# Attention with 16 heads on Trainium2: two key tiles' values in one run, a third buffer of exponentials, maxima 6, 6, 4, and a later refinement of the reciprocal

## The chip, the cores and the metric

One Trainium2 chip, all 8 cores. The batch of 16 sequences is split by sequence: each core gets two and works alone. The metric is the device time in microseconds of the slowest core, lower is better.

## The reference, cut to what matters

```python
h = jnp.maximum(_layernorm(x, axis=-1), 0.0)       # x: (16, 512, 512) f32
q, k, v = heads(h @ Wq + bq), heads(h @ Wk + bk), heads(h @ Wv + bv)   # 16 heads of 32
scores = jnp.einsum('bhqd,bhkd->bhqk', q, k) * scale
scores = jnp.where(adj[:, None] == 0, -jnp.inf, scores)
attn = jax.nn.softmax(scores, axis=-1)
out = jnp.einsum('bhqk,bhkd->bhqd', attn, v)
x = x + out @ Wo + bo                               # all in f32
```

## The kernel before

Each core has two sequences (`b` = 0 and 1) of 512 tokens. The 16 heads of a sequence go in four groups of four (`g`), and a group of a sequence is a **unit**, `u = 4*b + g`, so there are units 0 to 7. The 512 keys of a unit are four key tiles of 128 (`s` = 0 to 3). The work of a unit runs in four **slots**, one for each `s`.

In slot `s`, TensorE makes the scores of the four heads of key tile `s`, transposed (128 keys by 512 queries, with the mask and minus the row's maximum added by extra rows). ScalarE turns each into an exponential, into the buffer `probs[:, s % 2, j]`: two buffers, each with the four heads of one key tile. The values of a key tile (`values`, L1111) are four matmuls of 128x32 weights, one per head, each into its own 32 output partitions of one PSUM bank; so TensorE works there in four column tiles beside each other. They are accumulated over the four key tiles. The denominators: GpSimd adds the exponentials of the key tiles into `prob_sum` (`add_tiles`, L549 and L556; VectorE adds the last tile of head 3, L855), and TensorE sums them over the partitions with ones (`sums`, L1120), again in column tiles, at the end of slot 0 of the next unit.

Everything else is woven into the slots by `steps_of` and the table `WORK`. While unit `u` runs, TensorE also makes, for the row maxima of unit `u+1`, 16 products of queries by keys (`maximum`, L1051); each goes to one of three banks (`MAX_BANKS`), VectorE adds the mask and takes the maximum (L809). `MAX_SHARE` says how many of the 16 stand in each slot: 5, 7, 4, 0. In slot 3 the item `m` turns the maxima (L1024); ScalarE and VectorE split them in high and low parts (L636, L826), and SP sends them as two rows into the stack of the next unit (L435). The first score of unit `u+1` waits for these rows. Items `q` (slot 0) and `k` (slot 1) project the queries and keys of unit `u+2` in three parts of four matmuls (L993); ScalarE makes the high part (L628), VectorE the low part (L819), and SP then issues 12 DMAs (L426) that copy both into the stack. The first maximum product of the next unit waits for these. SP issues in the order of its program: the 12 of `k` come ahead of the two rows of `m`.

Other items: `h` transposes the next sequence's rows, `v` and `w` project values (units 3 and 4), `b` transposes the mask (unit 3), `o` is an output projection (units 5 and 6). Items take two PSUM banks in turn; item number `k` waits until item `k-2` has been emptied. Item `d` (last of slot 0) is the bank of the sums: ScalarE makes the reciprocal as exp(-ln) in slot 1 (L643, L703), VectorE refines it by a Newton step (`refine`, L841 and L845) that also empties the bank. So the second item after `d` waits for `refine`: in units 1 and 3 an item of slot 1 (`h`, `b`), in units 4 and 6 the first item of slot 2 (`v`, `o`), in units 2 and 5 only the `m` of slot 3.

The value run of a key tile stands one slot late on TensorE, after the last of the four scores:

```python
if what == (LAST_VALUES_AFTER[s] if last and g == G - 1 else VALUES_AFTER):
    if s > 0:
        values(b, g, s - 1)
    elif u > 0:
        values(b if g > 0 else b - 1, (g - 1) % 4, T - 1)
```

So there is a lone run in slots 1, 2 and 3, and that of key tile 3 stands in slot 0 of the next unit, right before `sums`. At some starts of a unit TensorE runs small products that only keep it busy (`keep_warm`, L1039); ahead of units 6 and 7 these wait for all but the last of the exponentials of the unit before (`WARM_ROWS`). Unit 7 has no maxima, and its denominators come from TensorE alone.

## Time and profile before

| | |
|---|---|
| median of 3 runs | 257.44 us (257.11 to 259.18) |
| profiled execution, its own time | 258.4 us |
| its span, slowest core (4) | 256.6 us |
| spans of the eight cores | 253.7 to 256.6 us |
| granted TensorE clock | 1.000 (one core 0.999) |
| TensorE busy | 239.0 us (93%) |
| VectorE, ScalarE, GpSimd busy | 168.2, 149.1, 138.3 us |

The span is from the first to the last instruction of the slowest core; the execution's own time has 1.8 us around it. Busy time of TensorE counts pipelined matmuls from start to end, so it overstates how full it is.

### The profile page before, as it was taken

The numbers are of one execution on the slowest core, as the hardware profiler recorded it, in microseconds if no ns is written. First come the engines' busy times: TensorE is split into PE (matmuls) and PEld (weight loads), VectorE is DVE, ScalarE is ACT, GpSimd is POOL, SyncE is SP. The second block draws the span as 40 slices with busy tenths as digits, with TensorE's granted clock in tenths as the row PEclk, the third lists the DMA queues.
The fourth block names the chain that finished last, engine by engine and source line by source line (L and its number), as shares of the span: only waits on it lengthen the run. The fifth ranks groups of instructions, "written<-read, shape, count | busy, mean of one in ns | idle before, by whom it ended". The sixth has DMA issues, their size and how long they took to land.

```text
span 256.6 us, 4123 instructions; the slowest of 8 cores (253.7 to 256.6 us)
## 1 busy us (share of the span) xinstructions
PE 239.0 (93%) x1322; PEld 147.5 (57%) x1337; DVE 168.2 (66%) x381; ACT 149.1 (58%) x262; POOL 138.3 (54%) x110
## 2 busy tenths in 40 slices
PE   7579999989899989988999999999999999989994
PEld 7468877764356545634556656656635466534473
DVE  1785693368687946779775075906797769578444
ACT  1455214666368646856886779476955374776630
POOL 4236600737834990599276906773598356963200
PEclk9999999999999999999999999999999999999999
DMA  6991889513700474064007300468237101110004
GB/s 150 301 315 63 203 194 239 150 73 82 167 0 3 107 167 141 3 142 105 1 3 169 80 0 3 103 147 228 100 71 178 43 0 41 45 43 0 0 3 163
DMA packets 15133, 25.84 MB, mean 101 GB/s; under 512 B 2428, under 2 KB 2696, under 8 KB 15112
## 3 DMA queue, kind: packets, MB, share of 16 engines
q1 hardware_dynamic: 15024, 25.55, 38.5%
q8 instruction: 11, 0.18, 0.3%
q14 instruction: 10, 0.08, 0.1%
q10 hardware_dynamic: 88, 0.02, 0.1%
HBM read 10.75 MB, written 2.10 MB: 50 GB/s over the span
## 4 chain that ended last, share of the span: by engine, by line
PE 58%; DVE 12%; ACT 10%; issue 8%; DMA 5%; SPq 3%; POOL 1%; ACTq 0%; DVEq 0%; POOLq 0%
PE work L993 19%; PE score L1086 8%; PE max L1051 7%; PE value L1111 7%; ACT probs L687 4%; DVE max L809 3%; PE score L993 3%; DMA stacks<-top_lo 3%; PE score L1085 3%; SPq L426 3%; PE work L1120 2%; DMA x_sb<-in_x_dram 2%; PE max L1105 2%; DVE h_lo L823 1%; DVE work L841 1%
## 5 line engine op out<-in xcount | busy, mean ns | idle before, releaser
L809 DVE CUSTOM_DVE_ANT_0 max<-max,mask_q 128x512 f32<-128x512 f32 x128 | 86.8, 709 | 38.4 <-PE max L1051 37.7
L687 ACT ACTIVATE probs<-score 128x512 f32<-128x512 f32 x123 | 70.4, 596 | 48.9 <-PE score L1086 44.9
L556 POOL TENSOR_TENSOR prob_sum<-prob_sum,probs 128x512 f32<-128x512 f32 x49 | 63.1, 1317 | 9.9 <-ACT probs L687 9.6
L1086 PE MATMUL score<-stacks 98*128 98x512 f32 x123 | 61.3, 514 | 1.4 <-DVE score L874 0.7
L549 POOL TENSOR_TENSOR prob_sum<-probs 128x512 f32<-128x512 f32 x28 | 35.8, 1298 | 34.6 <-ACT recip L643 27.0
L1051 PE MATMUL max<-stacks 96*128 96x512 f32 x128 | 51.7, 418 | 1.6 <-DVE top L809 0.9
L1051 PEld LDWEIGHTS max<-stacks 96*128 96x128 f32 x128 | 24.0, 189 | 20.0 <-DVE top L809 9.1
L1111 PE MATMUL value<-probs,v_sb 128*32 128x512 f32 x256 | 34.0, 603 | 0.0
L1086 PEld LDWEIGHTS score<-stacks 98*128 98x128 f32 x123 | 24.0, 195 | 5.7 <-issue 1.7
L693 ACT CAST score<-mask_k 128x512 f32<-128x512 bf16 x40 | 23.6, 590 | 1.9
L1085 PE MATMUL score<-mask_k,identb 128*128 128x512 bf16 x59 | 22.9, 388 | 1.7 <-ACT probs L687 1.4
L1085 PEld LDWEIGHTS score<-mask_k,identb 128*128 128x128 bf16 x74 | 7.2, 97 | 22.9 <-issue 12.0
L809 DVE DVE_READ_ACCUMULATOR2_ANT top<- 128x1 f32 x128 | 18.0, 141 | 0.0
L628 ACT ACTIVATE parts<-work,bias_cols 128x512 fp32r<-128x512 f32 x14 | 9.6, 688 | 10.3 <-PE work L993 10.2
L532 POOL TENSOR_TENSOR attn_lo<-attn,attn_hi 128x512 fp32r<-128x512 f32 x4 | 5.3, 1329 | 16.9 <-ACT attn_hi L711 16.9
L563 POOL TENSOR_TENSOR wo_lo<-res,wo_hi 128x2048 fp32r<-128x2048 f32 x1 | 4.6, 4574 | 16.8 <-ACT wo_hi L618 16.8
L1111 PEld LDWEIGHTS value<-probs,v_sb 128*32 128x32 f32 x256 | 5.4, 108 | 12.5 <-issue 11.5
L526 POOL TENSOR_TENSOR attn<-attn,newton 128x512 f32<-128x512 f32 x7 | 10.0, 1433 | 4.4 <-DVE newton L845 4.4
L819 DVE SCALAR_TENSOR_TENSOR parts<-work,bias_cols,parts 128x512 fp32r<-128x512 f32 x14 | 10.4, 746 | 2.8 <-ACT parts L628 2.8
L639 ACT COPY v_sb<-work 128x512 f32<-128x512 f32 x7 | 4.1, 586 | 12.2 <-PE work L993 12.2
L826 DVE SCALAR_TENSOR_TENSOR top_lo<-work,top_hi 16x128 fp32r<-16x128 f32 x7 | 2.0, 279 | 13.6 <-ACT top_hi L636 13.6
L1039 PE MATMUL value<-identb 128*128 128x128 bf16 x122 | 8.7, 238 | 1.9 <-POOL identf L509 1.9
(151 smaller groups left out, 382.1 us busy)
## 6 DMA issues: line engine op xcount, KB each, us to landing
stacks<-parts SPq DMA_DIRECT2D x84, 128.0 KB, 2.4
x_sb<-in_x_dram SPq DMA_DIRECT2D x12, 256.0 KB, 5.5
stacks<-attn_hi SPq DMA_DIRECT2D x12, 128.0 KB, 6.6
probs<-in_L_gnn_Wq_dram SPq DMA_DIRECT2D x2, 512.0 KB, 7.9
probs<-in_L_gnn_Wk_dram SPq DMA_DIRECT2D x2, 512.0 KB, 9.9
res<-in_adj_dram SPq DMA_DIRECT2D x4, 256.0 KB, 9.5
prob_sum<-in_L_gnn_Wv_dram SPq DMA_DIRECT2D x1, 1024.0 KB, 12.9
res<-in_L_gnn_Wo_dram SPq DMA_DIRECT2D x1, 1024.0 KB, 8.4
```

The costliest lines, as they stand in the source:

```text
L526: pool.tensor_tensor(attn[:, g % 2, :], attn[:, g % 2, :], newton[:, :], ALU.mult).then_inc(attn_scaled, 1)
L549: pool.tensor_tensor(prob_sum[:, j, :], probs[:, 0, j, :], probs[:, 1, j, :], ALU.add).then_inc(add_done, 1)
L556: pool.tensor_tensor(prob_sum[:, j, :], prob_sum[:, j, :], probs[:, s % 2, j, :], ALU.add).then_inc(add_done, 1)
L687: act.activation(probs[:, s % 2, j, :], score_bank_of(u, s, j)[:, :], ACT.Exp, scale=SCALE).then_inc(exp_done, 1)
L693: act.copy(score_bank[j % 2][:, :], mask_k[:, s, :]).then_inc(score_seeded, 1)
L809: dve.tensor_tensor_reduce(scores[:, :], scores[:, :], mask_q[:, t, :], 1.0, NEG_MAX, ALU.add, ALU.max, top[:, j * T + t:j * T + t + 1]).t ...
L819: dve.scalar_tensor_tensor(lo[kind], bank_[:, :], bias[kind][:, nth:nth + 1], hi[kind], ALU.add, ALU.subtract).then_inc(split_ready, 1)
L993: mm = pe.matmul(to[:, :], lhs, rhs, start=(n == 0), stop=(n == len(pairs) - 1))
L1051: pe.matmul(max_bank_of(phase, g, n)[:, :], q_stack[0:3 * DH, slot, j, t * P:(t + 1) * P], k_stack[0:3 * DH, slot, j, :], start=True, stop ...
L1085: pe.matmul(to[:, :], identb[:, :], mask_k[:, s, :], start=True, stop=False)
L1086: pe.matmul(to[:, :], k_stack[0:3 * DH + 2, slot, j, s * P:(s + 1) * P], q_stack[0:3 * DH + 2, slot, j, :], start=False, stop=True, skip_g ...
L1111: mm = pe.matmul(value_bank[DH * j:DH * (j + 1), :], v_sb[:, s, h * DH:(h + 1) * DH], probs[:, s % 2, j, :], start=(s == 0), stop=(s == T ...
```

## The change

Six edits. (1) In units 1 to 6 ("paired") the values of key tiles 0 and 1 run together in slot 2, after the last score (in unit 3 after the first score and its maximum product), and those of key tiles 2 and 3 run together in slot 0 of the next unit. Slots 1 and 3 have none. (2) For this the exponentials of units 1 to 6 go round three buffers: the two of before and a third that lies in `res` (units 1 to 3) or `x_sb` (units 4 to 6); the waits of ScalarE, of GpSimd and of SP's loads follow. (3) The value run comes after the maximum product that follows its score, not before. (4) `MAX_SHARE` is 6, 6, 4, 0. (5) `refine` moves on VectorE from the third maximum of slot 1 to the start of slot 2, but stays in slot 1 in units 1 and 3. (6) As `x_sb` is in use until unit 6 is done, the second sequence's residual is loaded in unit 7, and GpSimd adds the output bias to it, in place of VectorE.

```diff
-MAX_SHARE = [5, 7, 4, 0]
-MAX_FIRST = [0, 5, 12, 16]
+MAX_SHARE = [6, 6, 4, 0]
+MAX_FIRST = [0, 6, 12, 16]
...
+        def paired(u):
+            return 0 < u < B * G - 1
+        def slot_of(u, s):
+            return "0x1"[(u * T + s - T) % 3] if paired(u) else "01"[s % 2]
+        def exps(u, s, j):
+            slot = slot_of(u, s)
+            if slot == "x":
+                return (res if u < G else x_sb)[:, j, :]
+            return probs[:, int(slot), j, :]
...
                             sp.wait_ge(mask_ready, T)
+                            sp.wait_ge(value_done, (G - 1) * T + (T - 1))
+                            sp.wait_ge(add_done, (G - 1) * ADDS + 2 * HG)
                             load_residual(b - 1)
-                        if (g, s) == (1, 0) and last:
-                            sp.wait_ge(mask_ready, B * T)
+                        if (g, s) == (3, 0) and last:
+                            sp.wait_ge(value_done, (B * G - 2) * T + (T - 1))
+                            sp.wait_ge(add_done, (B * G - 2) * ADDS + 2 * HG)
                             load_residual(b)
...
+            last_residual_bias(LAST_RESIDUAL_BIAS[0])
             normalise(B * G - 2, G - 2)
             attention_lo(B * G - 2, G - 2)
+            last_residual_bias(LAST_RESIDUAL_BIAS[1])
...
+            def refine_slot(b, g, refine_at):
+                if (b, g) == (B - 1, G - 1):
+                    return 2, refine_at
+                return (1, refine_at) if len(slot_items(b, g, 1)) > 1 else (2, 0)
...
-                            if s == (2 if last and g == 3 else 1) and number == refine_at and u > 0:
+                            if (s, number) == refine_slot(b, g, refine_at) and u > 0:
                                 refine(u - 1, work_bank(b, g, 0, slot_items(b, g, 0)[-1][0]))
...
+                            if paired(u) and s == 2 and ahead == (0 if any(it[1] == "w" for it in items) else VALUES_AFTER):
+                                for done in (0, 1):
+                                    values(b, g, done)
+                            if ahead == (LAST_VALUES_AFTER[s] if last and g == G - 1 else VALUES_AFTER):
+                                if s > 0 and not paired(u):
+                                    values(b, g, s - 1)
+                                if s == 0 and u > 0:
+                                    for done in (T - 2, T - 1) if paired(u - 1) else (T - 1,):
+                                        values(b if g > 0 else b - 1, (g - 1) % 4, done)
```

## Rows read from the trace of the kernel before

**Rows 1.** The page's busy time and share of the span, TensorE.

```profile
PE 239.0 (93%) x1322; PEld 147.5 (57%) x1337; DVE 168.2 (66%) x381; ACT 149.1 (58%) x262; POOL 138.3 (54%) x110
```

**Rows 2.** TensorE in time order (start us, us), unit 2, slot 1: around a lone run.

```profile
103.98 0.40 PE L1051 MATMUL max<-stacks 96*128 96x512 f32 x1
...
106.77 0.40 PE L1086 MATMUL score<-stacks 98*128 98x512 f32 x1
107.10 1.06 PE L1111 MATMUL value<-probs,v_sb 128*32 128x512 f32 x8
108.10 0.88 PE L1051 MATMUL max<-stacks 96*128 96x512 f32 x2
```

**Rows 3.** TensorE in time order, unit 2, slots 0 and 1: values, then sums.

```profile
99.80 1.06 PE L1111 MATMUL value<-probs,v_sb 128*32 128x512 f32 x8
100.69 1.04 PE L1120 MATMUL work<-prob_sum,ones 128*32 128x512 f32 x8
101.66 0.39 PE L1085 MATMUL score<-mask_k,identb 128*128 128x512 bf16 x1
```

**Rows 4.** TensorE in time order, unit 2's slots 2 and 3 to unit 3.

```profile
112.00 1.06 PE L1111 MATMUL value<-probs,v_sb 128*32 128x512 f32 x8
...
114.59 0.27 PE L1024 MATMUL work<-identf,top 128*16 128x128 f32 x1 [0.63 <-DVE top L809]
...
116.61 1.06 PE L1111 MATMUL value<-probs,v_sb 128*32 128x512 f32 x8
...
119.31 0.47 PE L1051 MATMUL max<-stacks 96*128 96x512 f32 x1 [0.51 <-DMA stacks<-parts]
120.01 0.39 PE L1085 MATMUL score<-mask_k,identb 128*128 128x512 bf16 x1 [0.23 <-DMA stacks<-top_lo]
```

**Rows 5.** VectorE in time order, unit 2, slot 1.

```profile
104.57 0.70 DVE L809 CUSTOM_DVE_ANT_0 max<-max,mask_q 128x512 f32<-128x512 f32 x1 [0.40 <-PE max L1051]
...
106.34 0.70 DVE L841 SCALAR_TENSOR_TENSOR work<-work,recip 128x512 f32<-128x512 f32 x1 [1.02 <-ACT recip L703]
107.08 0.69 DVE L845 SCALAR_TENSOR_TENSOR newton<-work,recip 128x512 f32<-128x512 f32 x1
...
108.94 0.74 DVE L819 SCALAR_TENSOR_TENSOR parts<-work,bias_cols,parts 128x512 fp32r<-128x512 f32 x1
```

**Rows 6.** SP's queue in time order, unit 2: DMA issues.

```profile
109.71 7.72 SPq L426 DMA_DIRECT2D stacks<-parts  x12
117.48 0.60 SPq L435 DMA_DIRECT2D stacks<-top_hi  x1
118.12 0.59 SPq L435 DMA_DIRECT2D stacks<-top_lo  x1
```

**Rows 7.** TensorE in time order, from unit 3 to unit 4.

```profile
145.57 0.62 PE L1021 MATMUL work<-identb,mask_q 128*128 128x128 bf16 x8
146.66 1.20 PE L993 MATMUL work<-h_hi,wq_hi 128*128 128x512 f32 x4 [0.46 <-ACT mask_k L648]
```

**Rows 8.** TensorE in time order, unit 4.

```profile
158.73 0.40 PE L1086 MATMUL score<-stacks 98*128 98x512 f32 x1
...
163.28 1.09 PE L993 MATMUL work<-wv_hi,h_hi 128*128 128x512 f32 x4
```

**Rows 9.** TensorE in time order, units 6 and 7.

```profile
217.72 1.07 PE L1111 MATMUL value<-probs,v_sb 128*32 128x512 f32 x8
...
224.07 0.84 PE L1039 MATMUL score<-identb 128*128 128x128 bf16 x12
224.78 0.58 PE L1086 MATMUL score<-stacks 98*128 98x512 f32 x1
...
227.93 0.50 PE L1086 MATMUL score<-stacks 98*128 98x512 f32 x1 [0.68 <-DVE score L874]
```

**Rows 10.** VectorE in time order, end of unit 6: the output bias.

```profile
221.11 3.24 DVE L929 TENSOR_TENSOR x_sb<-x_sb,bo_all 128x512 f32<-128x512 f32 x2
```

**Rows 11.** TensorE in time order, in the prologue: its longest idle time.

```profile
9.39 1.11 PE L1016 MATMUL work<-identf,x_sb 128*128 128x128 f32 x8 [2.56 <-DVE x_sb L790]
```

More of the change, by code:

```diff
@@ L91 @@
 RESIDUAL_BIAS = {(1, 1): (0, 1), (1, 3): (2, 3)}
-LAST_RESIDUAL_BIAS = {(2, 3): (0, 1), (3, 3): (2, 3)}
+LAST_RESIDUAL_BIAS = ((0, 1), (2, 3))
 LAST_SEEDED_FROM = 2
@@ L382, in build_kernel, with held_before @@
         last_banks = max_bank[1:] + [last_work_bank, bank_number(B - 1, len(of_batch[B - 1]) + 1)]
+        def paired(u):
[7 more added lines that the diff above has]
+            return probs[:, int(slot), j, :]
+        def held_before(u, s):
+            mine = (slot_of(u, s), slot_of(u, s) == "x" and u < G)
+            held = [(v, r) for v, r in itertools.product(range(B * G), range(T))
+                    if (v, r) < (u, s) and (slot_of(v, r), slot_of(v, r) == "x" and v < G) == mine]
+            return held[-1] if held else None
         def residual(b):
@@ L597, in _, with last_residual_bias @@
                             add_tiles(b, g, s, None if last else b + 1)
+            def last_residual_bias(tiles):
+                pool.wait_ge(last_res_in, T * DMA)
+                pool.wait_ge(bo_in, DMA)
+                for t in tiles:
+                    pool.tensor_tensor(x_sb[:, t, :], x_sb[:, t, :], bo_all[:, :], ALU.add).then_inc(last_res_ready, 1)
+            last_residual_bias(LAST_RESIDUAL_BIAS[0])
             normalise(B * G - 2, G - 2)
             attention_lo(B * G - 2, G - 2)
+            last_residual_bias(LAST_RESIDUAL_BIAS[1])
         @block.scalar
@@ L677, in exponential @@
                 u = b * G + g
+                held = held_before(u, s)
                 if j == 0:
-                    wait(act, value_done, u * T + (s - 1))
-                if s == 1 and j in VECTOR_ADDS:
-                    wait(act, vector_add_done, (u - 1) * len(VECTOR_ADDS) + VECTOR_ADDS.index(j) + 1)
-                elif u < B * G - 1 or s < 2:
-                    wait(act, add_done, u * ADDS + {0: 5 + j - ADDS, 1: 9 + j - ADDS, 2: j + 1, 3: j + 1}[s])
+                    if held is not None:
+                        act.wait_ge(value_done, held[0] * T + held[1] + 1)
+                    elif slot_of(u, s) == "x" and u < G:
+                        act.wait_ge(w_split["o"], 1)
+                    elif slot_of(u, s) == "x":
+                        act.wait_ge(mask_ready, B * T)
+                if held is not None and held[1] == T - 1 and j in VECTOR_ADDS:
+                    act.wait_ge(vector_add_done, held[0] * len(VECTOR_ADDS) + VECTOR_ADDS.index(j) + 1)
+                elif held is not None and held[0] < B * G - 1:
+                    act.wait_ge(add_done, held[0] * ADDS + j + {0: 1, 1: 1, 2: 5, 3: 9}[held[1]])
                 act.wait_ge(score_full, u * SCORES + (s * HG + j + 1))
-                act.activation(probs[:, s % 2, j, :], score_bank_of(u, s, j)[:, :], ACT.Exp,
+                act.activation(exps(u, s, j), score_bank_of(u, s, j)[:, :], ACT.Exp,
                                scale=SCALE).then_inc(exp_done, 1)
@@ L924, in aside @@
                         dve.tensor_tensor(res[:, t, :], res[:, t, :], bo_all[:, :], ALU.add).then_inc(res_ready, 1)
-                if last and (g, s) in LAST_RESIDUAL_BIAS:
-                    dve.wait_ge(last_res_in, T * DMA)
-                    for t in LAST_RESIDUAL_BIAS[g, s]:
-                        dve.tensor_tensor(x_sb[:, t, :], x_sb[:, t, :], bo_all[:, :], ALU.add).then_inc(last_res_ready, 1)
                 if not last:
@@ L1231, in _ @@
                         items = slot_items(b, g, s)
-                        for step, what in steps_of(items, s, MASKED_LATER[b * G + g]):
+                        steps = steps_of(items, s, MASKED_LATER[b * G + g])
+                        for number, (step, what) in enumerate(steps):
                             if step == "score":
                                 score(b, g, s, what, stack_slot(phase, g))
-                                if what == (LAST_VALUES_AFTER[s] if last and g == G - 1 else VALUES_AFTER):
-                                    if s > 0:
-                                        values(b, g, s - 1)
-                                    elif u > 0:
-                                        values(b if g > 0 else b - 1, (g - 1) % 4, T - 1)
+                            ahead = what if step == "score" else None
+                            if step == "max" and not (last and g == 3):
+                                maximum(u + 1, phase, g + 1, what)
+                                ahead = steps[number - 1][1] if steps[number - 1][0] == "score" else None
+                            elif (steps + [(None, None)])[number + 1][0] == "max" and not (last and g == 3):
+                                ahead = None
+                            if paired(u) and s == 2 and ahead == (0 if any(it[1] == "w" for it in items) else VALUES_AFTER):
[7 more added lines that the diff above has]
+                                        values(b if g > 0 else b - 1, (g - 1) % 4, done)
                             if step == "part":
@@ L1245, in _ @@
                                 run_item(b, g, s, n, kind, nth, part)
-                            if step == "max" and not (last and g == 3):
-                                maximum(u + 1, phase, g + 1, what)
                         if s == 0 and u > 0:
```

15 lines of the change are left out of this document (8 added, 7 removed).

## Prediction

> **What bounds the kernel now.** I read the busy times first. TensorE is at 93% and no other engine is near it [rows 1], at full clock, so what lengthens or shortens TensorE's own stream counts, as long as it is the stream that is waited for. Then I read TensorE in time order, unit by unit, and asked at each unit's start what ended last. There the units differ. Into unit 3 TensorE stands 0.51 us for the stack's DMAs and 0.23 us for the rows of the maxima [rows 4]. These are late because SP is issuing: its 12 stack DMAs take 7.72 us and the two rows only follow, the second issued at 118.12, 1.89 us before the score [rows 4, 6]. The 12 start when VectorE has made the low part of `k`, which ends at 109.68, behind a refinement that itself stood 1.02 us for the reciprocal [rows 5]. So unit 2, once its slot 1 has begun, is bound by ScalarE's reciprocal, VectorE and SP; TensorE has slack of 0.63 + 0.51 + 0.23 us and more. Units 0 and 1 end the same way. Units 3, 4 and 6 end with TensorE's stream (unit 3 with 0.46 us for ScalarE's mask copy [rows 7]). Slot 0 is everywhere TensorE alone: it has no idle time there from unit 1 on.
>
> **What a run costs.** A lone run: the score before it starts at 106.77 and would let the next product in after 0.23 us (the pitch of full-width products), at 107.00; the product after the run starts at 108.10. That is 1.10 us [rows 2], and where another 512-column f32 product follows, that one takes 0.10 us longer. Values followed by sums: the second group starts 0.89 us after the first and the pair ends 1.86 us after its start [rows 3]. So a group that joins a run costs 0.88 us, and each join saves 0.22 us, or 0.32 us with the slow product. There are 12 joins (two in each of units 1 to 6): 12 x 0.32 = 3.8 us at most, if nothing new waits. The Trainium skill, page "TensorEngine Tiling (Array Packing)", section "Tiling Modes", says that changing the tiling mode drains the engine. The rows show such a cost; by that rule alone the change would win the 3.8 us, which is the first rival below.
>
> **Slot 0.** It gets the values of key tile 2 of the unit before, +0.88 us, and a sixth maximum product, +0.23 us, both into a stretch with no idle time: +1.11 us in units 2 to 6. Unit 1 gets the product alone, +0.23. In unit 0 the product falls in an idle 0.8 us ahead of slot 1's first score: 0.
>
> **From slot 1 to the next unit's first score.** TensorE's own work falls by 0.32 (join in slot 2), 1.20 (the lone run of slot 3 with its slow product) and 0.23 (one product less): 1.75 us. What ends last afterwards is worked out for each unit.
>
> Unit 1: `refine` stays in slot 1, so the chain reciprocal, refinement, two maxima, low part of `k`, 12 issues, rows is the same, and the next unit starts at the same distance: 0. TensorE merely idles longer.
>
> Unit 2: `refine` is out of the way. The last product ahead of `k`'s low part starts one pitch before the score at 106.77, at 106.54; VectorE follows a product by 0.59 us (103.98 to 104.57 [rows 2, 5]), takes 0.65 to 0.75 us over it, and the low part starts at 107.88 in place of 108.94. SP and the rows move by the same 1.06 us [rows 6]. TensorE is there earlier. -1.06.
>
> Unit 3: `refine` stays; item `b` in slot 1 waits for it now that no value run stands ahead (about 0.65 us of new idle). Up to slot 3 the stream gains 0.25 us. The next `q` waits for ScalarE: values copy, two exponentials, mask copy. This chain starts when the last `w` part ends and does not care that the value run before the `b`s is gone. `q` starts about 0.47 us earlier than 146.66 [rows 7]. -0.47.
>
> Unit 4: here the moved `refine` has a victim. Item `v` in slot 2 takes the bank of the sums and waits for it. `k`'s successor is at 158.73 [rows 8]. VectorE: last but one maximum of the slot from 159.55, low part, last maximum, each 0.65 to 0.75, then two refinement steps, 1.43 us together [rows 5]: done at about 163.1. TensorE would be at `v` at 161.6, so it waits some 1.5 us and starts it at 163.15, against 163.28 before [rows 8]: what the missing run of slot 1 gave is given back. The run of two then costs 0.88 more than the lone one did, and slot 3 gives 1.20. -0.13 + 0.88 - 1.20 = about -0.4; the rows (second issued at 172.0) are in time by some 0.4 us. I take -0.37.
>
> Unit 5: no item in slot 2, so `refine` holds up only VectorE: it delays the last product by 1.0 us, which swallows most of the join and of the shorter slot 1. The stream gains 0.54 up to the last scores, and the keep-warm products then wait for exponentials in place of standing behind a value run: -1.0. SP's rows (low part of `k` 1.15 us earlier) are ready before.
>
> Unit 6: as unit 4, with an `o` in the place of `v`: again a wait of about 1.5 us for `refine`, then +0.88. The run starts about where that at 217.72 stood and ends 0.8 us later. Slot 3's missing run can't be used: the keep-warm products at 224.07 [rows 9] wait for the third exponential of key tile 3, which is 0.8 us later (to 224.37), and unit 7 starts at 225.08, not 224.78. +0.30.
>
> Unit 7: two groups in place of one in slot 0, +0.88, but the 0.68 us for VectorE's mask copy [rows 9] goes, since VectorE no longer adds the output bias (3.24 us, GpSimd beside it, [rows 10]) right before, and the slow product goes with it. -0.05. The residual's load and four GpSimd adds lie in unit 7, where GpSimd is idle most of the time; the last consumer is more than 10 us later. If they slid behind the normalisation there, it would cost at most their 5 to 7 us on GpSimd less that slack: nothing. The third buffer costs no instruction; its waits are for values and sums two slots older than before. The wait of 0.28 us for exponentials in slot 3 of unit 2 goes too, under SP's cover. SP's new waits (for a value run of unit 3, of unit 6) have nothing urgent behind them.
>
> **The sum.** Units 0 to 7: 0, +0.23, +0.05, +0.64, +0.74, +0.11, +1.41, -0.05 = +3.1 us. The profiled execution, 258.4 us (256.6 of span and 1.8 around it), would take 261.5; the median of the runs is 1.0 us lower, so 257.44 + 3.1 = 260.5.
>
> **Rivals.** (A) The joins pay in full and slot 3's hole is filled: -3.8 us, and -0.6 for the wait for the last maximum: 253.3 us. For it speaks that TensorE is busiest by far; against it that a run in slot 3 stands where rows and masks are awaited anyway [rows 4, 7], and that slot 0 has no such cover. 0.12. (B) Moving values is as I say, but VectorE gets to `refine` in time (or its wait costs little), so `v` and `o` are not held: units 4 and 6 give 1.3 us each. +3.1 - 2.6 = +0.5: 257.9 us. It needs VectorE 1.3 us ahead of my walk in slot 1. In front of it are three operations that each stand in the trace at 0.65 us or more; for it only that VectorE's idle second for the reciprocal [rows 5] is gone. 0.28, including mixes with the units' slack used better. (C) The forecast, slower: TensorE's work moves from covered places to slot 0, and `refine` holds two items. It decides as soon as slot 0's +1.11 x 5 exceeds what the ends of units give back (2.6 us here). 0.50. (D) TensorE idles in larger pieces (1 to 2 us at `v`, `o` and the unit's ends) and its clock falls to 1.2 GHz for a while; one such stretch that doubles 3 us of work costs 3 us: 263.5. Early on TensorE idles for 2.56 us and the granted clock stays at 1.000 [rows 11], which speaks against. The Trainium skill, page "TensorE: Matmul & The Clock Gate", section "Why this matters for your kernels", warns that idle gaps between bursts of matmuls bring the engine back to the lower clock; by that rule D gains weight with each wait I add, by this trace the gaps stay within what the clock has borne. 0.05. (E) The change does not act as written: the third buffer's waits keep ScalarE back, so exponentials come late in slot 0 and slot 1, 0.3 us a unit on top of B: 259.5. Nothing in the waits speaks for it. 0.05.
>
> **Numbers.** 260.5 us; a measurement here tells about 1% (2.6 us) from no change, so the bounds are 254.9 and 260.0. The forecast's own range is 259.2 to 262.0 (the walk's ends are good to 0.3 us in five units). The range takes in B and reaches toward A: 256.0 to 262.3. Faster by over 1%: 0.13 (A and a little). Slower by over 1%: D and two thirds to three quarters of C and some of E: 0.47. Within 1%: 0.40.
>
> **What would show it.** In TensorE's order after: slots 1 and 3 without a value run; slot 0 about 7.2 us long from unit 2 on (6.1 to 6.2 before); waits at the `v` of unit 4 and the `o` of unit 6 named after the refinement or VectorE, over 1 us each; a wait of 0.7 us at `b` in unit 3; idle time ahead of units 2 and 3 grown to 1 us or more, named after the stack's DMAs; the 12 issues of unit 2 1.06 us nearer to slot 1. I am wrong if unit 4 or 6 is shorter than before, if slot 0 has grown by clearly less than 1.1 us, or if the clock is below 1.

## The result, and the profile after

The changed kernel takes 265.64 us (median of 4 runs, 265.24 to 266.23); the kernel before, timed beside it, 258.31 (257.11 to 259.63). The ratio is 1.0294 (95% interval 1.0259 to 1.0330): slower by 2.9%, where I had forecast 1.2% slower, and outside my range. At times a whole die runs some per cent longer at a lower granted clock, and the ratios leave such executions out (of the changed kernels below only one, the 262.72 us of experiment 4).

The page of the kernel after has the same busy time for TensorE as [rows 1], in a span of 263.8 us instead of 256.6. So the 7.2 us are time in which it stood, and some of its busy time ran at a lower clock, as the rows below show.

```profile
span 263.8 us, 4136 instructions; the slowest of 8 cores (258.9 to 263.8 us)
PE 239.0 (91%) x1337; PEld 150.8 (57%) x1337; DVE 165.9 (63%) x377; ACT 148.4 (56%) x262; POOL 141.6 (54%) x114
```

The view of the cores (span, mean granted clock) shows something that before no core had by more than 0.001: seven of eight cores are below full clock, and the one that is not is also the fastest. (In other executions a core of the kernel before is at 0.99 too, but seldom: 9 of 104 beside experiment 1. Of the kernel after it is 27 of 32 in four executions.)

```profile
core 3: 263.2 us, clock 0.985
...
core 5: 258.9 us, clock 1.000
core 6: 263.8 us, clock 0.991
```

**Unit by unit.** I compared the first score of each unit on the slowest core of either profile (4 before, 6 after). Units 0 to 6 changed by -0.5, +0.1, -0.1, **+5.4**, +0.5, +0.1 and +1.4 us; the walk had 0, +0.2, +0.1, **+0.6**, +0.7, +0.1 and +1.4. Unit 7 to the end changed by +0.1. So one unit carries the miss. TensorE in time order there (core 6; start, us; idle time before it in brackets):

```profile
119.12 0.47 PE L1093 MATMUL max<-stacks 96*128 96x512 f32 x1 [1.12 <-DMA stacks<-parts]
119.79 0.39 PE L1127 MATMUL score<-mask_k,identb 128*128 128x512 bf16 x1 [0.20 <-DMA stacks<-top_lo]
...
121.20 1.10 PE L1035 MATMUL work<-h_lo,wq_hi 128*128 128x512 f32 x4
124.69 0.50 PE L1093 MATMUL max<-stacks 96*128 96x512 f32 x1 [2.39 <-DVE top L849]
125.02 1.21 PE L1035 MATMUL work<-h_hi,wq_lo 128*128 128x512 f32 x4
126.03 0.63 PE L1128 MATMUL score<-stacks 98*128 98x512 f32 x1
...
127.87 1.73 PE L1153 MATMUL value<-probs,v_sb 128*32 128x512 f32 x8
```

The first two lines answer to the last two of [rows 4]: the unit begins where it did, with more idle time ahead of it (1.12 for 0.51), as forecast. Then TensorE stands 2.39 us for VectorE, in a place where the walk had nothing, and afterwards a score takes 0.63 us in place of 0.40 and the first value run 1.73 in place of 1.06. The windows say why (us; busy time and count of each engine; then granted clock, DMA share, GB/s):

```profile
122.00:125.00 3.00, 0.61 (x3) 0.30 (x2) 2.78 (x7) 0.87 (x2) 0.37 (x1) 1.00 0.00 0
125.00:128.00 3.00, 3.00 (x13) 1.89 (x15) 2.87 (x10) 1.57 (x3) 0.00 (x0) 0.64 0.00 0
128.00:131.00 3.00, 3.00 (x24) 0.63 (x22) 1.30 (x4) 1.43 (x3) 1.28 (x1) 0.79 0.00 0
```

With a granted clock of 0.64 and 0.79, at most 3 x 0.36 + 3 x 0.21 = 1.7 us of full-speed work is lost. With the 2.39 us that is 4.1 of the 4.7 us by which the unit exceeds the walk.

**What VectorE was doing.** Its timeline (first fence) and GpSimd's (second), same core:

```profile
115.95 0.28 DVE L866 SCALAR_TENSOR_TENSOR top_lo<-work,top_hi 16x128 fp32r<-16x128 f32 x1 [1.90 <-ACT top_hi L670]
116.16 7.50 DVE L839 TENSOR_SCALAR mask_q<-x_sb 128x512 bf16<-128x512 int32 x4
123.88 0.70 DVE L849 CUSTOM_DVE_ANT_0 max<-max,mask_q 128x512 f32<-128x512 f32 x1 [0.22 <-DVE mask_q L839]
```

```profile
116.14 3.74 POOL L581 TENSOR_TENSOR prob_sum<-prob_sum,res 128x512 f32<-128x512 f32 x3
119.84 1.29 POOL L557 TENSOR_TENSOR attn_lo<-attn,attn_hi 128x512 fp32r<-128x512 f32 x1
121.08 1.29 POOL L551 TENSOR_TENSOR attn<-attn,newton 128x512 f32<-128x512 f32 x1
```

`convert_mask` turns the second sequence's mask into bf16 at the end of unit 2, four instructions on VectorE; unit 3's maxima queue behind them. GpSimd adds at the same time. The view by tile gives each conversion's least, median and longest time in ns. After, core 6, in the prologue without GpSimd beside it and in unit 2:

```profile
L839 DVE TENSOR_SCALAR mask_q<-res x4: 417/419/421, 22.5 to 23.5; 128x512 bf16<-128x512 int32 x4
L839 DVE TENSOR_SCALAR mask_q<-x_sb x4: 412/412/6496, 116.2 to 123.2; 128x512 bf16<-128x512 int32 x4
```

After, core 5 (full clock), and before, core 4:

```profile
L839 DVE TENSOR_SCALAR mask_q<-x_sb x4: 1496/1500/1535, 114.5 to 118.8; 128x512 bf16<-128x512 int32 x4
```

```profile
L799 DVE TENSOR_SCALAR mask_q<-x_sb x4: 1328/1497/1500, 115.4 to 119.5; 128x512 bf16<-128x512 int32 x4
```

A conversion takes 0.42 us alone. Before, on all cores, and after on core 5, the two engines took turns: each conversion 1.3 to 1.5 us, 5.6 to 5.8 in all. After, on seven cores, one conversion took 6.5 us and ended only when five GpSimd instructions, back to back, were through; the other three then took 0.41 each. VectorE's first maximum of unit 3 begins 4.1 us after TensorE's first score there (123.88 and 119.79), where before it was 1.2 (121.21 and 120.01). The Trainium skill, page "SBUF — State Buffer", section "SBUF: two separate sides", says that the port pair of VectorE and GpSimd is an exclusive lock held for a whole instruction. The rows fit such a lock, though none shows which port the conversion uses; by them the loser can also lose several times in a row.

### The profile page after: what moved, and what is told of

Read it like the earlier page. It is cut to its first block, busy times and chain, and to the rows that moved or that the text cites. A ratio compares the mean times of both kernels' runs of the same rounds, so it can differ in the third digit from the quotient of the medians.

```text
span 263.8 us, 4136 instructions; the slowest of 8 cores (258.9 to 263.8 us)
## 1 busy us (share of the span) xinstructions
PE 239.0 (91%) x1337; PEld 150.8 (57%) x1337; DVE 165.9 (63%) x377; ACT 148.4 (56%) x262; POOL 141.6 (54%) x114
## 4 chain that ended last, share of the span: by engine, by line
PE 69%; DVE 9%; DMA 7%; ACT 7%; SPq 4%; issue 3%; ACTq 0%; DVEq 0%
PE work L1035 22%; PE value L1153 10%; PE max L1093 9%; PE score L1128 8%; PE score L1127 5%; DMA probs<-in_L_gnn_Wq_dram 3%; PE score L1035 3%; DMA stacks<-top_lo 3%; DVE mask_q L839 3%; SPq L448 3%; PE work L1162 2%; ACT probs L727 2%; DVE max L849 2%; PE max L1147 2%; DVE work L881 1%
## 5 line engine op out<-in xcount | busy, mean ns | idle before, releaser
L727 ACT ACTIVATE probs<-score 128x512 f32<-128x512 f32 x91 | 52.3, 595 | 36.6 <-PE score L1128 34.4
L1128 PE MATMUL score<-stacks 98*128 98x512 f32 x123 | 62.0, 517 | 0.0
L1093 PE MATMUL max<-stacks 96*128 96x512 f32 x128 | 51.0, 408 | 6.5 <-DVE top L849 3.8
L581 POOL TENSOR_TENSOR prob_sum<-prob_sum,probs 128x512 f32<-128x512 f32 x35 | 44.0, 1278 | 5.8 <-ACT probs L727 5.5
L1093 PEld LDWEIGHTS max<-stacks 96*128 96x128 f32 x128 | 24.5, 192 | 14.8 <-DVE top L849 6.6
L1127 PE MATMUL score<-mask_k,identb 128*128 128x512 bf16 x74 | 28.7, 388 | 3.8 <-ACT probs L727 1.4
L574 POOL TENSOR_TENSOR prob_sum<-probs 128x512 f32<-128x512 f32 x12 | 15.2, 1286 | 18.8 <-ACT recip L677 10.9
L1153 PE MATMUL value<-probs,v_sb 128*32 128x512 f32 x192 | 25.2, 613 | 0.0
L727 ACT ACTIVATE x_sb<-score 128x512 f32<-128x512 f32 x16 | 9.1, 594 | 10.1 <-PE score L1128 10.1
L727 ACT ACTIVATE res<-score 128x512 f32<-128x512 f32 x16 | 9.2, 596 | 9.1 <-PE score L1128 7.4
```

Of the source, the lines that this page charges most:

```text
L574: pool.tensor_tensor(prob_sum[:, j, :], exps(u, 0, j), exps(u, 1, j), ALU.add).then_inc(add_done, 1)
L581: pool.tensor_tensor(prob_sum[:, j, :], prob_sum[:, j, :], exps(u, s, j), ALU.add).then_inc(add_done, 1)
L727: act.activation(exps(u, s, j), score_bank_of(u, s, j)[:, :], ACT.Exp, scale=SCALE).then_inc(exp_done, 1)
L1093: pe.matmul(max_bank_of(phase, g, n)[:, :], q_stack[0:3 * DH, slot, j, t * P:(t + 1) * P], k_stack[0:3 * DH, slot, j, :], start=True, stop ...
L1127: pe.matmul(to[:, :], identb[:, :], mask_k[:, s, :], start=True, stop=False)
L1128: pe.matmul(to[:, :], k_stack[0:3 * DH + 2, slot, j, s * P:(s + 1) * P], q_stack[0:3 * DH + 2, slot, j, :], start=False, stop=True, skip_g ...
```

## The experiments

Ratios are to the kernel before, measured beside each kernel, with 95% intervals. The **wait** is one line for GpSimd, ahead of its adds for key tile 3 in unit 2.

**1. The wait.**

```diff
 for s in range(1, 4):
+    if (b, g, s) == (0, 2, 3):
+        pool.wait_ge(mask_ready, 2 * T)
     if not (last and g == 3):
         add_tiles(b, g, s, None if last else b + 1)
```

> The changed kernel, and GpSimd waits for the second sequence's mask conversion ahead of its adds of unit 2's key tile 3, so that VectorE finds GpSimd idle. Theory W (GpSimd's unbroken adds keep VectorE off the conversion for 7.5 us; unit 4's maxima are late; TensorE idles 2.4 us and its clock then falls): the four conversions take about 1.7 us in all plus at most 1.3 us of waiting, TensorE has no wait over 0.5 us for VectorE's maxima in unit 3's slot 0, every core's clock is 1.000 there, and the time is what the walk ahead gave for everything else: 260 to 262 us, ratio 1.009 to 1.015. Rival (the conversion is a bystander, the five extra micro-seconds of unit 3 are the longer slot 0 and its waits): within 1 us of the changed kernel, ratio 1.025 or more.

Measured 261.58 us (261.04 to 262.01), ratio 1.0099 (1.0065 to 1.0133). Core 4's conversions, and what unit 3 became:

```profile
L841 DVE TENSOR_SCALAR mask_q<-x_sb x4: 405/406/410, 113.9 to 114.9; 128x512 bf16<-128x512 int32 x4
```

```profile
117.54 0.39 PE L1129 MATMUL score<-mask_k,identb 128*128 128x512 bf16 x1 [0.23 <-DMA stacks<-top_lo]
...
145.32 1.19 PE L1037 MATMUL work<-h_hi,wq_hi 128*128 128x512 f32 x4 [1.08 <-ACT mask_k L684]
...
146.59 0.39 PE L1129 MATMUL score<-mask_k,identb 128*128 128x512 bf16 x1
```

Unit 3 takes 146.59 - 117.54 = 29.05 us against 27.92 before: +1.1, where the walk had +0.6. So the starvation and its consequences cost 1.0294 - 1.0099 = 0.0195, 5.0 us, and what is left is +2.6 us, near the forecast's +3.1. At the start of unit 3 every core is at full clock, as expected. But three of the eight cores fall below it elsewhere: core 1 right behind the 1.14 us of waiting at `v` of unit 4 (granted clock 0.50 in the next 3 us), core 3 behind the 1.44 us at `o` of unit 6 (0.59), core 5 behind 1.25 us ahead of unit 0 (0.69). The first two are waits that rival D named.

**2. The same wait in the kernel before.**

> The kernel before with only the wait: GpSimd's adds for key tile 3 in unit 2 stand behind VectorE's mask conversion. Theory: before, the conversion took 5.6 us interleaved with the adds on every core, and only one maximum product or two of unit 3 waited for it, behind SP's rows; done alone it takes 1.7 us and the adds start that much later. The unit's start is bound by SP, so nothing moves: 256.8 to 258.8, ratio 0.995 to 1.003. Rival (the wait itself is a gain of about 4 us wherever it is put, and the gain in the kernel after had nothing to do with starvation): 253.5, ratio 0.985. Other rival: the adds 1.7 us later hold the sums of unit 3's slot 0 and cost 0.5 to 1 us.

Measured 258.63 us (257.26 to 260.12), ratio 1.0006 (0.9971 to 1.0041). The wait is worth nothing by itself; it repairs what the change broke.

**3. Work for TensorE while VectorE is starved.** The kernel after, with 44 keep-warm products ahead of unit 3's fourth maximum product:

```diff
+if (u, n) == (4, 3):
+    number = item_number(0, 3, 0, 1)[0]
+    wait_bank(0, number)
+    keep_warm(bank_number(0, number), 44)
 wait(pe, max_done, u * MAXIMA + (n + 1 - MAX_BANKS))
```

> The changed kernel, and TensorE runs 44 small products (about 2.5 us) into the idle work bank ahead of unit 4's fourth maximum product, where it idled for 2.4 us. Nothing else moves. If the fall of the clock costs by itself, the idle time of 2.4 us stays (filled), the granted clock stays at 1.000 and 2 to 3.5 us come off: ratio 1.016 to 1.022. If the low clock was hidden behind waits: within 1 us of the changed kernel, ratio 1.026 to 1.031.

Measured 267.69 us (266.87 to 270.71), ratio 1.0357 (1.0274 to 1.0439): a miss. In the profiled execution the clock did stay up behind the filled gap (six cores at 1.000, two at 0.994 and 0.997; in the other three executions 7 of 24 cores were lower), so there the fall follows the idle time. But units 6 and 7 show new waits of about 1 us for the rows of the maxima on core 1; with a third one they make 2.2 us, against 0.7 in the kernel after. In unit 6 the score stands 2.6 us behind the end of the second row's issue instead of 1.8; why the transfer took longer I did not find. The clock's share of the 5.0 us is not measured by this run.

**4. Lone runs again, everything else of the change kept.** Each value run at its old place; no wait.

```diff
-if paired(u) and s == 2 and ahead == (0 if any(it[1] == "w" for it in items) else VALUES_AFTER):
-    for done in (0, 1):
-        values(b, g, done)
 if ahead == (LAST_VALUES_AFTER[s] if last and g == G - 1 else VALUES_AFTER):
-    if s > 0 and not paired(u):
+    if s > 0:
         values(b, g, s - 1)
     if s == 0 and u > 0:
-        for done in (T - 2, T - 1) if paired(u - 1) else (T - 1,):
+        for done in (T - 1,):
```

> The changed kernel with the value runs back where they were, one key tile at a time and one slot late, after the maximum product; three buffers, 6, 6, 4 and the later refinement stay. If moving the runs is what makes slot 0 0.88 us longer in units 2 to 6 and what takes the cover from the item that waits for the refinement, slot 0 is 6.3 to 6.5 us long, the waits at the items of units 4 and 6 fall under 0.6 us, and the time is 257 to 260 us if the mask conversion is not starved (ratio 0.995 to 1.008) and 3 to 4 us more if it is. Rival (the runs are neutral, only the refinement and the mask conversion cost): 1.02 or more.

Measured 258.50 us (256.91 to 262.72), ratio 0.9984 (0.9950 to 1.0019). It hides two kinds of core: four (0, 1, 2, 5) with spans of 255.1 to 256.3 us below full clock, four with 250.1 to 252.2 at 1.000.

```profile
core 0: 256.3 us, clock 0.993
...
core 3: 251.4 us, clock 1.000
...
core 7: 250.1 us, clock 1.000
```

Core 0 is starved (first fence), core 3 took turns (second), with one program and within one execution:

```profile
L839 DVE TENSOR_SCALAR mask_q<-x_sb x4: 414/414/7350, 113.4 to 121.3; 128x512 bf16<-128x512 int32 x4
```

```profile
L839 DVE TENSOR_SCALAR mask_q<-x_sb x4: 1156/1497/1501, 111.9 to 115.8; 128x512 bf16<-128x512 int32 x4
```

So the starvation doesn't come from the joined runs, and the cores without it were already 3.6 us faster than before (medians of their spans, 251.4 and 255.05).

**5. The wait and lone runs.**

> The kernel after with two edits: every value run alone again and at its old place (a slot behind its exponentials, key tile 3 in the next slot 0), and GpSimd waiting for VectorE's mask conversion ahead of its adds for key tile 3 in unit 2. The third buffer, the 6/6/4 spread, the late refinement and the moved bias stay. Theory (the starved conversion and the joined runs are two separate losses, the rest is a gain): all eight cores look like the undisturbed ones of the kernel with lone runs, which took 250 to 252 us of span against 254 to 256.6 before. Time 252.5 to 255, ratio 0.978 to 0.988. Rival (the joins do save what the lone runs' drains cost, 0.22 to 0.32 us each, and the wait is what helped): 3.8 us above the kernel with the wait and joined runs, so about 265, ratio 1.025. Second rival (the wait costs GpSimd's adds their place where nothing was starved): 256 to 258, no difference from before.

Measured 254.47 us (253.81 to 255.34), ratio 0.9845 (0.9783 to 0.9908). The two theories of experiments 1 and 4 add up. Against experiment 1 the twelve joins cost 0.0254, **6.6 us**, and the rest of the change gains 4.0. Clock falls don't make this difference: the cores at full clock, over all executions, have a median span of 257.8 us in experiment 1 and of 251.1 here.

**6. Half of the joins.** With the wait, key tile 2's run back in slot 3; key tiles 0 and 1 stay joined in slot 2.

```diff
-    if s > 0 and not paired(u):
+    if s > 0 and (not paired(u) or s == 3):
```

(and slot 0 takes only key tile 3's).

> The kernel after with the wait, and with one half of the joins undone: key tile 2's values are back in slot 3, and slot 0 takes key tile 3's alone, so that only the run of two in slot 2 is left. The walk of the prediction says that moving key tile 2 to slot 0 adds 0.88 us in an uncovered place five times (4.4 us) and takes 1.2 us out of slot 3, where 0.2 to 1.2 us of it is used per unit; undone it gives about 2.5 us against the kernel with the wait: 259.0, with 258 to 260, ratio 1.000 to 1.005. Rival (slot 3's runs cost their drain in full and slot 0 only gains the join's price): each unit loses 0.32 us, +1.9 us, 263.5, ratio 1.018.

Measured 257.97 us (257.17 to 259.58), ratio 1.0003 (0.9969 to 1.0038). Moving key tile 2 to slot 0 costs 0.0096, 2.5 us, as the walk had it. The surprise is the other half: joining 0 and 1 in slot 2 costs 0.0158, 4.1 us, where the walk let it save its 0.32 us unless something waits. TensorE in unit 4, half joined on core 4 (first), then lone on core 4:

```profile
160.19 1.20 PE L1037 MATMUL work<-wv_hi,h_hi 128*128 128x512 f32 x4 [1.15 <-DVE newton L887]
...
164.10 1.06 PE L1155 MATMUL value<-probs,v_sb 128*32 128x512 f32 x8
164.99 1.04 PE L1155 MATMUL value<-x_sb,v_sb 128*32 128x512 f32 x8
```

```profile
155.52 1.07 PE L1155 MATMUL value<-probs,v_sb 128*32 128x512 f32 x8
...
158.70 1.19 PE L1037 MATMUL work<-wv_hi,h_hi 128*128 128x512 f32 x4 [0.61 <-DVE newton L887]
...
162.61 1.06 PE L1155 MATMUL value<-x_sb,v_sb 128*32 128x512 f32 x8
```

The lone run at 155.52 fills TensorE's time while it would wait anyway. Joined, it leaves a longer wait for the refinement (1.15 for 0.61) and stands behind it. Experiment 8 shows that this wait is the smaller part of the 4.1 us.

**7. The refinement late only in units 2 and 5,** with the half of the joins.

```diff
-return (1, refine_at) if len(slot_items(b, g, 1)) > 1 else (2, 0)
+return (2, 0) if (b, g) in ((0, 2), (1, 1)) else (1, refine_at)
```

> The kernel with the wait, key tiles 0 and 1 joined in slot 2, key tile 2 alone in slot 3 (257.97 us), with the refinement late only in units 2 and 5, where no item of slot 2 waits for it. Lone runs instead of that one join took 3.5 us less, and by the traces 0.9 us of it lies in each of units 4 and 6, where TensorE waits 1.2 to 1.4 us for the refinement ahead of v and o. Theory (a join whose saved time ends in the wait for the refinement costs its own length): with the wait gone the join costs nothing in these two units, 256.0 to 256.8, ratio 0.991 to 0.995. Rival (a run of two costs more than it saves whatever waits, because the next score and its exponentials come 0.9 us later): no gain, 257.5 to 258.5, or slower by what the refinement costs in slot 1.

Measured 255.89 us (255.77 to 257.16), ratio 0.9898 (0.9864 to 0.9932). Half joined with the change's choice, TensorE's waits for the refinement at `v` and `o` stand in the view of waits (core 4; in all, times, longest) as

```profile
PE work L1037 <- DVE newton L887: 2.6, 2, 1.4
```

and with this choice the line is gone (two waits of 0.4 us in units 1 and 3 stand in both). With it go 0.0105, 2.7 us.

**8. The same choice with lone runs.**

> The kernel with the wait and lone runs, with the refinement late only in units 2 and 5. Theory: the late refinement is worth keeping where no item of slot 2 waits for it and costs 0.6 us where one does, so the two waits of 0.6 us go: 253.3 to 254.3, ratio 0.980 to 0.985. Rival (in units 4 and 6 the refinement in slot 1 delays the maxima, the low part of k and so the rows of the next unit by as much as it frees): no change or up to 1 us slower, 254.5 to 255.5.

Measured 254.36 us (254.02 to 254.97), ratio 0.9830 (0.9789 to 0.9871), spans of 249.1 to 252.4: the fastest kernel here, though by its interval not told from experiment 5. The 1.2 us of waits are gone from the view, but the time hardly moved, because of the clock: in each of the four executions the slowest core, at 252.2 to 253.2 us, is one whose clock fell (0.992 or 0.993), in the profiled one in the prologue (core 2, 0.62 behind 2.60 us of idle time). The median span of the cores at full clock went from 251.1 to 249.3 us. So the theory holds where the clock does.

Against experiment 7, half the joins still cost 0.0068, 1.8 us, and 3.0 between the cores at full clock (252.3 and 249.3), with no wait at `v` and `o` left. So the refinement explains little of what this half costs. The two kernels in unit 4, core 4 of each, half joined (first), then lone:

```profile
157.42 0.38 PE L1129 MATMUL score<-mask_k,identb 128*128 128x512 bf16 x1 [0.41 <-ACT x_sb L729]
159.20 1.09 PE L1037 MATMUL work<-wv_hi,h_hi 128*128 128x512 f32 x4
```

```profile
156.82 1.06 PE L1155 MATMUL value<-probs,v_sb 128*32 128x512 f32 x8
159.23 1.10 PE L1037 MATMUL work<-wv_hi,h_hi 128*128 128x512 f32 x4
```

From the value run of slot 0 (149.40 and 149.28) to `v` it is 9.80 us without the lone run and 9.95 with it: leaving the run out of slot 1 gives 0.15 us of its 1.1, as TensorE then waits 0.41 us for a ScalarE exponential and the products around it come with longer gaps. In slot 2 the second group costs its 0.9 us in full. The waits that the half joined kernel has and the lone one hasn't are of this kind: 0.3 to 0.5 us for ScalarE's exponentials ahead of slot 2 or 3 in each of units 2 to 5, and 0.4 to 0.7 us for VectorE's maxima in units 2, 5 and 6 (core 4).

**9. The refinement in slot 1 everywhere,** with the wait; lone runs, then joined ones.

```diff
-return (1, refine_at) if len(slot_items(b, g, 1)) > 1 else (2, 0)
+return 1, refine_at
```

> The kernel with the wait and lone value runs (254.47 us, ratio 0.9845), with the reciprocal's refinement back in slot 1 in every unit. Theory of the prediction, unit by unit: the late refinement gives about 1 us in unit 2 (the stack's DMAs start earlier), gives about the same where no item of slot 2 waits for it (units 5, and 3 and 6 by the maxima), and costs 0.6 us each at the v of unit 4 and the o of unit 6, where the profile of the kernel with lone runs shows TensorE waiting for it. Undone: 1 to 2 us slower, 255.5 to 256.5, ratio 0.988 to 0.993. Rival (the gain against the kernel before is the third buffer's, since exponentials no longer stand behind sums and values two slots old): no change, 254 to 255. Second rival (the late refinement is the whole gain): 258, ratio 1.000.

Measured 257.13 us (255.27 to 257.77), ratio 0.9946 (0.9910 to 0.9982): slower by more than I expected. The clock is part of it: 58 of 80 cores are below 0.995, where experiment 5 has 1 of 32, and the cores at full clock have a median of 251.8 us against 251.1.

> As a_wait, and the refinement is back in slot 1 in every unit. If the moved refinement holds item v of unit 4 and item o of unit 6 for 1.2 to 1.5 us each, these waits fall to 0.3 us or less; units 2 and 5 get their k low part about 1.1 us later and lose 0.5 to 1.1 us each; together 0.5 to 1.5 us faster than a_wait (259.5 to 261). If the refinement in slot 2 is harmless: as a_wait or up to 2 us slower.

Measured 263.20 us (262.30 to 263.91), ratio 1.0161 (1.0121 to 1.0200): slower than experiment 1, where I expected faster. The waits at `v` and `o` went, but 27 of 32 cores are below full clock (7 of 32 in experiment 1); the five at full clock have a median of 257.3 us, for 257.8. The start of unit 3 in the lone kernel, core 5, with the windows around it:

```profile
117.09 0.77 PE L1095 MATMUL max<-stacks 96*128 96x512 f32 x1 [1.87 <-DMA stacks<-parts]
```

```profile
114.00:117.00 3.00, 1.22 (x8) 0.67 (x4) 0.44 (x2) 1.03 (x2) 2.48 (x3) 1.00 0.75 175
117.00:120.00 3.00, 2.91 (x7) 1.78 (x8) 1.96 (x4) 1.09 (x2) 3.00 (x4) 0.50 0.01 3
120.00:123.00 3.00, 3.00 (x9) 2.33 (x8) 1.62 (x6) 1.28 (x3) 1.15 (x1) 0.50 0.00 0
```

TensorE reaches the unit's start earlier than before, the chain of [rows 5, 6] through the refinement and the 12 issues doesn't, and the idle time grew to 1.87 us here and 2.39 on core 0 of the joined kernel (0.51 before). The clock halved at once. It need not: cores 4 and 6 of the same execution idle 2.01 and 2.02 us at this place and stay at 1.00. This is rival D at a place where I had entered only TensorE's idling at no cost.

**10. Is it that idle time, or the joins?** All joins and the wait, refinement late only in units 2 and 5.

> The kernel after with the wait, all joins kept, and the refinement late only in units 2 and 5. With the refinement in slot 1 everywhere the same kernel took 263.2 us where 259.5 to 261 was expected: TensorE stood 2.4 us at the start of unit 3 for the stack's DMAs, and seven cores show a granted clock of about 0.5 there for some us. Theory (the late refinement of unit 2 is worth its own 1 us of the DMAs' start, and the 1 to 1.5 us of slow clock besides; those of units 4 and 6 cost a wait for v and o of 1.2 to 1.4 us each): 259 to 260.5, ratio 1.003 to 1.010, no core below full clock at 116 to 126 us. Rival (the fall of the clock there comes from the joined runs, whatever the idle time before unit 3): the clock falls at 116 to 126 us here too and the time stays at 262 to 263.

Measured 259.19 us (258.11 to 260.54), ratio 1.0031 (0.9996 to 1.0065). Same place, core 2, with joined runs:

```profile
119.45 0.47 PE L1095 MATMUL max<-stacks 96*128 96x512 f32 x1 [1.10 <-DMA stacks<-parts]
```

```profile
117.00:120.00 3.00, 1.82 (x7) 0.95 (x6) 0.93 (x3) 2.32 (x4) 1.99 (x2) 1.00 0.58 133
120.00:123.00 3.00, 2.85 (x13) 2.18 (x14) 2.90 (x6) 2.05 (x4) 3.00 (x3) 1.00 0.00 0
```

No core is below full clock at this place (core 2's mean of 0.993 comes from the prologue, where it fell behind 1.85 us of idle time). With joins, the late refinement of units 2 and 5 is worth 0.0130, 3.4 us, against experiment 9, and leaving out that of units 4 and 6 0.0068, 1.8 us, against experiment 1.

**11. The spread of the maxima.** Alone in the kernel before, 6, 6, 4 in place of 5, 7, 4; and undone in the kernel of experiment 5.

```diff
-MAX_SHARE = [5, 7, 4, 0]
-MAX_FIRST = [0, 5, 12, 16]
+MAX_SHARE = [6, 6, 4, 0]
+MAX_FIRST = [0, 6, 12, 16]
```

> The kernel before with the maxima spread 6, 6, 4 in place of 5, 7, 4 and nothing else. The prediction has a maximum product at 0.23 us in slot 0, uncovered, in six units, and the same product out of slot 1, where it is covered in units 1 and 2 and gives 0.23 us elsewhere: +0.5 us in all, so 257.5 to 258.8, ratio 1.000 to 1.004. Rival (the spread is what makes the kernel with lone runs about 4 us faster on its undisturbed cores, because VectorE gets to the low part of k a maximum, 0.7 us, earlier in every unit): 2 to 4 us faster, 254 to 256, ratio 0.985 to 0.992.

Measured 259.52 us (257.75 to 261.09), ratio 1.0048 (1.0008 to 1.0087). Its trace tells more than its time: the starvation is there, on seven of eight cores, with nothing of the change but the spread. Core 4's conversions, and TensorE in unit 3, where it had no wait before:

```profile
L799 DVE TENSOR_SCALAR mask_q<-x_sb x4: 411/416/6975, 113.1 to 120.7; 128x512 bf16<-128x512 int32 x4
```

```profile
122.11 0.50 PE L1051 MATMUL max<-stacks 96*128 96x512 f32 x1 [1.20 <-DVE top L809]
```

Unit 3 takes 29.3 us (27.9 before). One execution of either kernel was profiled, so how often each is starved isn't known.

> The kernel with the wait and lone runs, with the maxima spread 5, 7, 4 again. Theory of the prediction: a sixth maximum in slot 0 costs 0.23 us uncovered in six units and returns it in slot 1 in four; the spread alone, put into the kernel before, measured 1.0048. Undone here: 0.3 to 1 us faster, 253.5 to 254.2, ratio 0.980 to 0.984. Rival (with the late refinement a seventh maximum in slot 1 is what makes VectorE late for the low part of k and for the refinement): 0.7 us later in units 2, 4 and 6, so 255.5 to 256.5, ratio 0.988 to 0.993.

Measured 256.62 us (254.91 to 258.03), ratio 0.9939 (0.9903 to 0.9975): the rival, or a little more, and not my theory. The waits for the refinement on core 7 grew from 1.2 us (core 6 of experiment 5) to:

```profile
PE work L1037 <- DVE newton L887: 1.8, 2, 0.9
```

The spread loses 1.2 us in the kernel before and gains 2.4 us beside a late refinement. It brings VectorE to the refinement one maximum sooner, which is seen in 0.6 us of these waits; the other 1.8 us I did not trace.

**All of them unit by unit.** The same profiled executions, counted from the first exponential of a unit to that of the next (unit 7: to the end), medians of the cores at full clock, us:

| experiment | unit 2 | 3 | 4 | 5 | 6 | 7 |
|---|---|---|---|---|---|---|
| kernel before | 24.4 | 27.9 | 26.8 | 24.9 | 25.2 | 31.0 |
| 1, all joins | 24.4 | 29.1 | 27.3 | 24.9 | 26.7 | 30.9 |
| 6, half of them | 23.5 | 28.5 | 27.6 | 24.4 | 26.1 | 30.3 |
| 5, lone runs | 23.4 | 27.4 | 26.8 | 23.7 | 25.3 | 30.3 |
| 7, half, refinement late in 2 and 5 | 23.4 | 28.5 | 26.7 | 24.4 | 25.1 | 30.3 |
| 8, lone, refinement late in 2 and 5 | 23.4 | 27.4 | 26.0 | 23.7 | 24.5 | 30.2 |

Key tile 2 in slot 0 costs 0.4 to 0.9 us in units 2, 3, 5 and 6 and in unit 7, and gives 0.35 in unit 4. Joining key tiles 0 and 1 costs 0.6 to 1.2 us in each of units 3 to 6, with the refinement late or not.

## Why the prediction was wrong

**The mechanism it named was there.** Slot 0 grew to 7.24 us (unit 4 after: 153.07 to 160.31; forecast 7.2). The stack's 12 issues of unit 2 begin 6.86 us behind slot 1's first score instead of 8.05 (-1.2; forecast -1.06). `v` of unit 4 and `o` of unit 6 wait for the refinement, answering to [rows 8] and [rows 9]:

```profile
169.18 1.19 PE L1035 MATMUL work<-wv_hi,h_hi 128*128 128x512 f32 x4 [1.16 <-DVE newton L885]
```

```profile
220.49 0.50 PE L1035 MATMUL work<-wo_hi,attn_hi 128*128 128x512 f32 x1 [1.45 <-DVE newton L885]
```

Forecast were 1.5 and 1.5. Units 1, 2, 5 and 6 came within 0.15 us of the walk, unit 4 within 0.3, unit 0 was 0.5 shorter than forecast. Two smaller signs missed: `b` in unit 3 waited 0.42 us, not 0.7, and unit 2 began without the wait of 1 us for the stack's DMAs. One of the signs of being wrong came true, a clock below 1. And the -0.05 of unit 7 doesn't follow from its own terms: 0.88 less 0.68 and 0.10 is +0.10, and +0.1 was measured.

**The step that failed is "Unit 3".** It said +0.64 (slot 0's 1.11 less 0.47 at the next `q`); measured +5.4. It followed TensorE, SP, ScalarE and VectorE's refinement, and left out the four mask conversions at the end of unit 2, which stood in VectorE's timeline of before at 1.3 to 1.5 us each beside GpSimd's adds, three times what they take in the prologue. I took the start of unit 3 as bound by SP's rows and did not ask what VectorE had in its queue behind the low part of the maxima. That queue then was 1.2 us late for TensorE's maxima, hidden by three banks; there was little left: one more maximum product in slot 0, alone, brought a wait of 1.20 us (experiment 11). How large the loss became (5.0 us, experiment 1) could not be read from before, where all cores took turns; that it was an exposed place could. The sixth maximum product, which the walk priced at 0.23 us in slot 0, is by experiment 11 enough to bring the starvation about.

**The rest of unit 3.** With the wait in, the unit still takes +1.1, not +0.64. The end of it was as I had it: `q` starts 3.23 us behind the start of the last `w` part (142.09, 145.32, core 4 of experiment 1), before 3.55 (143.11, 146.66), and its wait for the mask copy grew from 0.46 [rows 7] to 1.08. But up to that part TensorE is 1.45 us later (24.55 us from the unit's first score, 23.10 before) where the walk had 1.11 less 0.25, 0.86: slots 1 and 2 gave nothing back and took 0.3 us more.

**Rival D was underrated.** I gave the clock 0.05, because of [rows 11], 2.56 us of idle time at full clock. Gaps of 2.39 us (in unit 3 after) and of 1.87 us (experiment 9) are followed by 0.64 and 0.50, and in experiment 1 even the waits at `v` and `o`, 1.14 and 1.44 us, by 0.50 and 0.59 on one core each. One row at which nothing happened is no bound. The Trainium skill, page "TensorE: Matmul & The Clock Gate", section "Why this matters for your kernels", warns of idle gaps between bursts of matmuls, and of longer ones than these. The traces here bear the warning out for shorter gaps too, and the measurement decides. Only the loss after the gap is known by a row (1.7 us on core 6); with the clock kept up by extra products the time did not fall (experiment 3), so the split of the 5.0 us stays open.

**What the sum hid.** "+3.1" is close to the +2.6 left after experiment 1, but the parts are larger than any I wrote: joins +6.6, the rest -4.0. That the sum came out near is in part luck, as errors of the walk offset each other: unit 3 with the wait in +0.5, unit 0 -0.5, unit 4 -0.3. The walk charged the join in slot 2 only where something waits for the refinement, units 4 and 6; measured, this half costs 4.1 us (experiment 6) and lies in each of units 3 to 6, as the lone run stood where TensorE waits for ScalarE and VectorE anyway (experiment 8). In the rest, the late refinement is worth 2.6 us (0.9946 against 0.9845), of which only 0.7 shows between cores at full clock, and the spread 2.4 beside it. The two make more than the 4.0, so they overlap or something else costs. I had read the late refinement as 1.06 us in unit 2 and costs at `v` and `o`. The remainder (third buffer, moved bias) was not separated.

## What to carry to other kernels

Ahead of each place where one engine's slack shrinks, list everything in the other engines' queues there, the odd jobs that run once too, and compare each one's time with its time elsewhere in the same trace: an instruction at three times its own duration is contended and may get worse. A run of products that stands in front of a wait is nearly free (in unit 4 its removal gave 0.15 of 1.1 us); moved behind the wait it costs its whole length, more than the drain it saves here (6.6 us for twelve joins that could save 3.8 at most). A stall shortened upstream can lengthen idle time at the next gate enough to lose the clock, so price that gate with the clock's fall.

## What the chip showed that I had not expected

VectorE and GpSimd take turns or one starves, with the same program, on different cores of one execution: 1.5 us per conversion and GpSimd adds of 1.37 us each (4.11 for three, core 5), or 6.5 to 7.35 us for one conversion and undisturbed adds of 1.25 (3.74 for three, core 6). What decides between them I did not find; one maximum product moved from slot 1 to slot 0 brings the starvation on (experiment 11), and one semaphore wait removes it. And the length of a gap alone doesn't tell whether the granted clock of TensorE falls. At the start of unit 3 it fell to 0.5 after 1.87 us on one core and stayed at 1.00 after 2.01 and 2.02 us on two others of the same execution (experiment 9); in the prologue it stayed after 2.56 us [rows 11] and fell to 0.62 after 2.60 (experiment 8); at `v` it fell to 0.50 after 1.14 us on one core of eight (experiment 1). So the slowest core of a kernel is often one that lost 2 to 3 us in this way, and a small gain is seen better on the cores at full clock.
